# Scores on 64 array rows: even and odd heads in the two halves of TensorE, q and k projected transposed

## The diff under test

Every head has 64 rows of its own: 32 rows of two high parts, two rows for the maximum, 16 rows for the second product with a low part, the rest zero. The even head of a pair lies in rows 0 to 63, the odd one in rows 64 to 127, and each score product names only its half of the array; the two of a pair follow each other and write to different banks. The keys exist once. q and k are projected with features on the partitions (`qp`, `kp`, one batch ahead), split into high and low (`qk_high`, `qk_low`), and spread over the 128 rows by products with 0/1 matrices (`selq`, `selk`) that contract 32 rows. Values have jobs of their own (`v`). The maximum's rows are written by ScalarE for one pair of heads and by VectorE for the other. A group has five score jobs of 1024 columns in place of six of 896 and 768. GpSimd's stack copies and VectorE's per-tile splitting are gone.

```diff
-PART = 3 * HD
-MROW = 2 * PART
+HALF = P // 2
+MROW = 2 * HD
+LOW = MROW + 2
...
-    c[:, K_EVEN] = (p < PART) | (p == MROW) | (p == MROW + 1)
-    c[:, K_ODD] = ((p >= PART) & (p < MROW)) | (p == MROW + 2) | (p == MROW + 3)
+    c[:, K_ONE] = (p % HALF == MROW) | (p % HALF == MROW + 1)
+    c[:, K_PICK:K_PICK + 2 * HD] = p[:, None] % (2 * HD) == np.arange(2 * HD)[None, :]
...
-SCORES = [("a", (0,)), ("a", (1,)), ("b", (0, 1)), ("a", (2,)), ("a", (3,)), ("b", (2, 3))]
-EARLY = (0,)
+SCORES = [((0, 0, 0),), ((0, 1, 0), (0, 3, 3 * P)), ((1, 0, 0),), ((1, 1, 0), (1, 3, 3 * P)), ((0, 2, 0), (1, 2, 2 * P))]
...
+    names = [("gu", 0), ("selq", 0), ("selk", 0), ("v", 0), ("selq", 1), ("selk", 1), ("v", 1), ("gu", 1)]
...
-    names += [maxes[0][i] for i in range(len(MAXES)) if i not in EARLY] + [("gu", 2), ("mT", 0)]
+    names += maxes[0][:2] + [("selq", 2), ("selk", 2)] + maxes[0][2:4] + [("selq", 3), ("selk", 3)] + maxes[0][4:]
+    names += [("gu", 2), ("mT", 0)]
...
-        qs = sb("qs", [P, 2, PAIRS, P], f32r)
-        ks = sb("ks", [P, 2, PAIRS, P], f32r)
         QT = sb("QT", [P, PAIRS, S], f32r)
-        KT = [sb("KTe", [P, PAIRS, S], f32r), sb("KTo", [P, PAIRS, S], f32r)]
-        hT = [KT[0][:, 0:KH, :], KT[0][:, KH:2 * KH, :]]
+        KT = sb("KT", [P, PAIRS, S], f32r)
+        pick = sb("pick", [P, 4, P], f32r)
+        qk_high = sb("qk_high", [P, 2, KH, S], f32r)
+        qk_low = sb("qk_low", [P, 2, KH, S], f32r)
+        hT = [sb(f"hT_{part}", [P, KH, S], f32r) for part in ("high", "low")]
...
-                    if c == 0:
-                        for n in range(2):
-                            wait_drained(pe, ph, "kT", t, n)
+                    if i == 0:
+                        wait_drained(pe, ph, "selq", c)
+                        wait_drained(pe, ph, "selk", c)
                     z, keys = ps_of(ph, "max", c, i), (t + 1) * P
...
+                    n = len(heads) // 2
+                    stride = S // n if n > 1 else S
+                    for hh in heads:
+                        rows = slice(hh % 2 * HALF, hh % 2 * HALF + HALF)
+                        r, place = 2 * c + hh // 2, (hh - heads[0]) // 2
+                        o = hh % 2 * S + place * stride
+                        mm(z[:, o:o + keys], QT[rows, r, t * P:t * P + P], KT[rows, r, 0:keys], start=place == 0, stop=False)
+                    diagonal = z[:, :].rearrange("p (h n q) -> p h n q", h=2, n=n)[:, :, :, keys - P:keys]
+                    for h2 in range(2):
+                        last = mm(diagonal[:, h2, :, :], ident_b[:, :], tri_b[:, None, :].to_broadcast([P, n, P]),
                                   start=False, stop=True)
                     last.then_inc(filled[ph.slot("max", c, i)], 1)
...
+            def maxes_in_place(ph, b, c):
+                wait_drained(pe, ph, "mT", c)
+                pe.wait_ge(rows_copied, b * GROUPS + (c + 1))
             def scores(ph, c, which):
                 for i in which:
-                    part, heads = SCORES[i]
                     wait_free(pe, ph, "sT", c, i)
                     z = ps_of(ph, "sT", c, i)
...
+                    for r, kb, o in SCORES[i]:
+                        w = S - kb * P
+                        for h2 in range(2):
+                            rows = slice(h2 * HALF, h2 * HALF + HALF)
+                            last = mm(z[:, h2 * S + o:h2 * S + o + w], KT[rows, 2 * c + r, kb * P:kb * P + P], QT[rows, 2 * c + r, kb * P:S],
+                                      start=True, stop=True)
                     last.then_inc(filled[ph.slot("sT", c, i)], 1)
...
+            def projected(ph, w):
+                name = ("qp", "kp")[w]
+                wait_free(pe, ph, name)
+                z = ps_of(ph, name)
+                for m in range(KH):
                     steps = [(k, i, j) for i, j in PRODUCTS for k in range(KH)]
+                    o = w * H + m * P
                     for k, i, j in steps:
-                        last = mm(z[:, o:o + w], hT[j][:, k, t * P:t * P + P], wqkv_sb[i][:, k, o:o + w],
+                        last = mm(z[:, m * S:m * S + S], wqkv_sb[i][:, k, o:o + P], hT[j][:, k, :],
                                   start=(k, i, j) == steps[0], stop=(k, i, j) == steps[-1])
-                last.then_inc(filled[ph.slot("qkv", t)], 1)
+                last.then_inc(filled[ph.slot(name)], 1)
+            def picked(ph, w, c):
+                name = ("selq", "selk")[w]
+                wait_free(pe, ph, name, c)
+                z = ps_of(ph, name, c)
+                for i, part in enumerate((qk_high, qk_low)):
+                    for n in range(2):
+                        o = (2 * c + n) % 4 * 2 * HD
+                        last = mm(z[:, n * S:n * S + S], pick[o:o + 2 * HD, 2 * w + i, :], part[o:o + 2 * HD, w, c // 2, :],
+                                  start=i == 0, stop=i == 1)
+                last.then_inc(filled[ph.slot(name, c)], 1)
+            def vs(ph, i):
+                wait_free(pe, ph, "v", i)
+                z = ps_of(ph, "v", i)
+                for n in range(2):
+                    t = 2 * i + n
+                    steps = [(k, i, j) for i, j in PRODUCTS for k in range(KH)]
+                    for k, w, j in steps:
+                        last = mm(z[:, n * S:n * S + H], hT[j][:, k, t * P:t * P + P], wqkv_sb[w][:, k, 2 * H:3 * H],
+                                  start=(k, w, j) == steps[0], stop=(k, w, j) == steps[-1])
+                last.then_inc(filled[ph.slot("v", i)], 1)
...
-                qkv(ph, 2)
-                qkv(ph, 3)
+                else:
+                    pe.wait_ge(const_ready, 6)
+                    for name in ("qp", "kp"):
+                        wait_drained(pe, Phase("start"), name)
+                for i in range(2):
+                    picked(ph, 0, i)
+                    picked(ph, 1, i)
+                    vs(ph, i)
+                if shared:
+                    gate_up(ph, 1)
                 if not shared:
...
+                    pe.wait_ge(const_ready, 6)
+                maxima(ph, 0, range(2))
+                for c in (2, 3):
+                    picked(ph, 0, c)
+                    picked(ph, 1, c)
+                    maxima(ph, 0, range(2 * c - 2, 2 * c))
                 if shared:
                     gate_up(ph, 2)
                 negated_maxes(ph, b, 0)
                 for c in range(GROUPS - 1):
                     maxima(ph, c + 1, range(2))
-                    wait_drained(pe, ph, "mT", c)
-                    for i in range(6):
+                    maxes_in_place(ph, b, c)
+                    for i in range(len(SCORES)):
                         scores(ph, c, [i])
                         maxima(ph, c + 1, range(i + 2, min(i + 3, 6)))
-                    blocks = 1 if c == GROUPS - 2 else TB
+                    blocks = 1
                     if c > 0:
                         values(ph, b, c - 1, range(blocks))
                     negated_maxes(ph, b, c + 1)
-                    if blocks < TB:
+                    if c > 0:
                         values(ph, b, c - 1, range(blocks, TB))
-                wait_drained(pe, ph, "mT", GROUPS - 1)
+                maxes_in_place(ph, b, GROUPS - 1)
                 scores(ph, GROUPS - 1, range(3))
                 values(ph, b, GROUPS - 2)
-                scores(ph, GROUPS - 1, range(3, 6))
+                scores(ph, GROUPS - 1, range(3, len(SCORES)))
...
+            def projected(ph, w):
+                name = ("qp", "kp")[w]
+                wait_filled(act_e, ph, name)
+                go(qk_high[:, w, :, :], ps_of(ph, name)[:, :].rearrange("p (m q) -> p m q", m=KH), ACT.Copy,
+                   scale=HD ** -0.5 if w == 0 else 1.0).then_inc(qk_high_ready, 1)
+            def picked(ph, c):
+                wait_filled(act_e, ph, "selq", c)
+                go(QT[:, 2 * c:2 * c + 2, :], ps_of(ph, "selq", c)[:, :].rearrange("p (r q) -> p r q", r=2),
+                   ACT.Copy).then_inc(drained[ph.slot("selq", c)], 1)
+            def vs(ph, i):
+                wait_filled(act_e, ph, "v", i)
+                for n in range(2):
+                    last = go(V_heads[:, 2 * i + n, :, 0:HD], ps_of(ph, "v", i)[:, n * S:n * S + H].rearrange("p (h d) -> p h d", d=HD),
+                              ACT.Copy)
+                last.then_inc(drained[ph.slot("v", i)], 1)
...
-                    for r in range(2):
-                        o = P // 2 + r * (P // 4)
-                        last = go(QT[MROW:MROW + 4, 2 * c + r, :], ps_of(ph, "mT", c)[o:o + 4, 0:S], ACT.Copy)
+                    for h2 in range(2):
+                        o = h2 * HALF + MROW
+                        last = go(QT[o:o + 2, 2 * c, :], ps_of(ph, "mT", c)[h2 * 32:h2 * 32 + 2, 0:S], ACT.Copy)
                     last.then_inc(drained[ph.slot("mT", c)], 1)
...
+            def projected_low(ph, b, w):
+                name = ("qp", "kp")[w]
+                dve.wait_ge(qk_high_ready, b * 2 + (w + 1))
```

(111 more changed lines are left out.)

174 lines of the change are left out of this document (37 added, 137 removed).

## What the kernel has to compute

```python
x: (4, 512, 256);  NH, HD = 16, 16
x = layernorm(x)
q = (x @ w_q.T).reshape(b, s, NH, HD).transpose(0, 2, 1, 3)   # k, v alike
score = einsum('bhqd,bhkd->bhqk', q, k) / sqrt(HD)
score = where(causal mask, -inf, score)
o = einsum('bhqk,bhkd->bhqd', softmax(score), v)
x = x0 + layernorm(o.transpose(0, 2, 1, 3).reshape(b, s, H) @ w_o.T)
# then x + layernorm(inp + shared expert + top-4 of 32 experts)
```

## The kernel as it stood

| what | value |
|---|---|
| time, three runs | 599.5 us (597.22 to 599.89) |
| the profiled execution's span | 596.8 us |
| PE busy | 485.9 us (81%), 2880 products |
| PE weight loads | 368.6 us |
| DVE busy | 354.4 us (59%), 1052 instructions |
| ACT busy | 261.9 us (44%), 484 instructions |
| POOL busy | 195.4 us (33%) |
| HBM traffic | 94 GB/s over the span |

### One profiled run, no edit

The page is one execution under the profiler, slowest core; times in us unless marked ns, Lnnn a source line. Parts: engine busy times, 40 slices in busy tenths (PEclk is TensorE's granted clock), DMA queues, the critical chain, the costliest instruction groups (busy, mean ns, idle before and its releaser), DMA issues.

```text
span 596.8 us, 9210 instructions
## 1 busy us (share of the span) xinstructions
PE 485.9 (81%) x2880; PEld 368.6 (62%) x2880; DVE 354.4 (59%) x1052; ACT 261.9 (44%) x484; POOL 195.4 (33%) x276
## 2 busy tenths in 40 slices
PE   1997988499998989999899989997898888888000
PEld 1785647487666879666688866686685555555000
DVE  5565744739859766867774977566512333333097
ACT  3534662244874236578403677622323433333012
POOL 6102230100333721134460123371370444455333
PEclk9957999689999999999999999998798999999655
DMA  8950000000000210000011000012406999997654
GB/s 282 360 204 0 2 1 1 1 1 0 1 2 10 101 59 0 0 0 0 34 60 36 1 1 1 2 39 75 121 16 184 245 256 263 248 262 170 130 186 141
DMA packets 38655, 52.18 MB, mean 87 GB/s; under 512 B 4295, under 2 KB 29677, under 8 KB 38496
## 3 DMA queue, kind: packets, MB, share of 16 engines
q1 hardware_dynamic: 30944, 43.27, 23.2%
q0 software_dynamic: 7680, 8.53, 7.2%
HBM read 32.25 MB, written 24.12 MB: 94 GB/s over the span
## 4 chain that ended last, share of the span: by engine, by line
PE 35%; DMA 16%; DVE 13%; issue 10%; POOL 5%; ACT 2%; DVEq 0%; POOLq 0%; SPq 0%; ACTq 0%
DMA acc_dram<-act_sb,tok 14%; PE ps L517 8%; POOL slots_dram L435 5%; PE ps L557 5%; PE ps L581 5%; PE ps L604 3%; PE ps L593 3%; PE ps L730 2%; PE ps L537 2%; PE ps L630 2%; PE ps L559 2%; DVE stats L1044 1%; PE ps L635 1%; DMA slots_dram<-xn,slot 1%; PE ps L766 1%
## 5 line engine op out<-in xcount | busy, mean ns | idle before, releaser
L1179 DVE TENSOR_REDUCE mx<-ps 128x4 f32<-128x1024 f32 (+2 forms) x96 | 95.6, 1040 | 27.8 <-PE ps L559 27.6
L457 POOL TENSOR_SCALAR_AFFINE_SELECT probs<-probs 128x256 f32<-128x256 f32 x128 | 50.6, 408 | 148.8 <-ACT probs L885 134.4
L435 POOL DMA_INDIRECT slots_dram<-xn,slot x64 | 63.0, 985 | 37.6 <-issue 26.4
L484 POOL DMA_INDIRECT acc_dram<-act_sb,tok x32 | 49.6, 1550 | 62.2 <-DMA acc_dram<-act_sb,tok 46.2
L885 ACT ACTIVATE probs<-ps 128x896 f32<-128x896 f32 x64 | 57.5, 917 | 15.6 <-PE ps L581 13.5
L557 PE MATMUL ps<-KTe,QT 128*128 128x256 f32 (+3 forms) x128 | 48.0, 382 | 0.6 <-ACT KTo L864 0.6
L557 PE MATMUL ps<-KTo,QT 128*128 128x256 f32 (+3 forms) x128 | 47.5, 378 | 0.0
L559 PE MATMUL ps<-tri_b,ident_b 128*128 128x128 bf16 (+2 forms) x176 | 46.3, 263 | 0.0
L766 PE MATMUL ps<-probs,act_sb 128*128 128x352 f32 x128 | 44.8, 474 | 0.5 <-ACT act_sb L975 0.5
L593 PE MATMUL ps<-probs,V 128*32 128x128 f32 (+3 forms) x512 | 40.3, 452 | 2.7 <-POOL probs L457 2.7
L975 ACT ACTIVATE act_sb<-ps,wn_sb 128x128 f32<-128x128 f32 x64 | 19.8, 363 | 49.4 <-PE ps L759 49.3
(11 more groups left out here) (171 smaller groups left out, 1076.0 us busy)
## 6 DMA issues: line engine op xcount, KB each, us to landing
probs<-in_wgu SPq DMA_DIRECT2D x32, 352.0 KB, 4.0
probs<-in_wd SPq DMA_DIRECT2D x32, 192.0 KB, 4.6
slots_dram<-probs SPq DMA_DIRECT2D x1, 4352.0 KB, 20.2
OT<-slots_dram SPq DMA_DIRECT2D x32, 136.0 KB, 3.1
acc_dram<-probs SPq DMA_DIRECT2D x1, 2176.0 KB, 24.2
acc_dram<-probs SPq DMA_DIRECT2D x4, 512.0 KB, 3.1
probs<-acc_dram SPq DMA_DIRECT2D x4, 512.0 KB, 7.1
out<-probs SPq DMA_DIRECT2D x4, 512.0 KB, 3.0
```

The costliest lines, as they stand in the source:

```text
L435: nc.gpsimd.indirect_dma_start(slots_dram, bass.IndirectOffsetOnAxis(ap=slot[:, t, k:k + 1].bitcast(u32), axis=0), xn[:, t, :], None, boun ...
L457: last = nc.gpsimd.affine_select(out=v, in_=v, compare_op=ALU.is_ge, fill=nothing, base=0, pattern=[[0, 2], [1, P]], channel_multiplier=-1)
L484: nc.gpsimd.indirect_dma_start(acc_dram[r % 2], bass.IndirectOffsetOnAxis(ap=tok[:, r:r + 1], axis=0), y[:, r, :], None, compute_op=ALU.ad ...
L1179: v.tensor_reduce(mx[:, t, 4 * c + heads[0]:4 * c + heads[0] + n], z, AX, ALU.max).then_inc(drained[ph.slot("max", c, i)], 1)
```

## Forecast, written ahead of the run

TensorE was taken to bound attention rounds, then VectorE. Gains of 13 us in rounds and 17 us in preparation make 30 us, less 8 for new waits: 577 us, range 564 to 593.

## On the chip

Slower: a run takes 2.3% more time than it did.

The changed kernel takes 612.2 us (609.24 to 615.51, four runs) against 598.95 us of the kernel before: a ratio of 1.023, 95% interval 1.020 to 1.026. It is slower, where 577 us was forecast. Ratios leave out a run that lies over 1.5% above the fastest of the same kernel.

The account below looks back on a forecast made before the run.

Parts of the forecast that it names:

- the 8.3 us of PE: Attention round: TensorE's need falls from 10.00 us to some 8.3 once 64-row halves run together and stack transposes go.
- 1.7 were forecast: Scores and maxima of an attention round: pairing saves 0.42 us in each of four pair sets, 1.7 us.
- The rival named as strongest: Halves do not overlap; row copies add 19 us in all against 17 us won in preparation: 602 us; slower given 0.07.
- VectorE as the next limit: Attention round: VectorE then binds with 8.8 us of work, about 9.2 with semaphores; gain 0.8 us a round, 13 us.
- the round of 10.0 us: Ten microseconds from 156, one four-head attention round with TensorE busy throughout; sixteen such rounds were assumed.
- The preparation: Preparing q and k falls from 13.3 us to about 7.5, projections grow 4.2 to 5.7: net 4.3 us a batch, 17 us.

Follow-up runs that it names:

- bursts: Changed kernel plus rows of products without waits (128 rows, 64-row pairs, single halves, alternations) behind TensorE's last expert product; 722.8 us in one run.

## Looking back

### Why the prediction was wrong

The prediction took PE for the limit of the attention rounds (10.0 us busy of 10.0), expected it to need 8.3 us once products on 64 rows ran in pairs, left VectorE as the new limit at 9.2 us a round, added 4.3 us a batch from a cheaper preparation of q and k, and came to 577 us. The kernel took 612.2 us, against 598.95 before. The step that failed is the 8.3 us of PE. It priced every product at the full clock, and it put nothing down for the changes between 64-row and 128-row products. In the middle round of each batch the clock was 1.2 GHz throughout, and TensorE was busy for all of its 12.0 us.

**The main cause is that the attention rounds fell to 1.2 GHz, and that at this clock TensorE, with its changes of shape, needs 12.0 us for a round, more than VectorE's chain of 9.6 to 9.8.** The table gives rounds from one transposition of maxima to the next, in us with the granted clock: the three of the second batch, then the sum of all twelve, three in each batch, and of the three stretches between them.

| kernel | first | middle | last | twelve rounds | between |
|---|---|---|---|---|---|
| before | 9.1 (1.00) | 9.9 (1.00) | 8.6 (1.00) | 113.7 | 212.0 |
| changed | 10.2 (0.80) | 12.0 (0.50) | 10.1 (0.95) | 131.4 | 212.7 |
| changed, six whole idle products a round | 9.0 (1.00) | 9.3 (1.00) | 10.2 (1.00) | 118.7 | 223.0 |
| changed, six idle pairs a round | 8.9 (1.00) | 9.4 (1.00) | 10.3 (1.00) | 116.5 | 217.6 |
| changed, masks on 64 rows too | 10.1 (0.80) | 10.1 (0.53) | 9.8 (1.00) | 117.4 | 211.6 |
| changed, scores on 128 rows like the masks | 9.9 (1.00) | 9.1 (1.00) | 10.0 (1.00) | 117.4 | 205.2 |
| changed, scores on 128 rows, masks on 64 | 10.5 (1.00) | 9.7 (1.00) | 11.1 (1.00) | 127.1 | 208.6 |

The trace of the changed kernel is 13.2 us longer than the one before. It reaches its first transposed maxima 5.1 us earlier, loses 17.7 us in the twelve rounds and 0.7 us between them, and is as long behind them. The loss in the rounds needs the low clock and the changes of shape together, since taking away either one removes 13 to 15 of the 17.7 us:

- With idle products in PE's waits every change of shape is still made and work is added. Yet from the second batch on the rounds run at full clock, and the middle one takes 9.3 or 9.4 us in place of 12.0. At full clock, then, the changes do not set a round's length here. The whole kernel took 606.6 us with whole products and 602.9 with pairs, because the stretches between the twelve rounds, which hold idle products too, are 10.3 and 4.9 us longer than in the changed kernel.
- With the mask products alone brought to 64 rows the middle round takes 10.1 us at nearly the same low clock (0.53), and the whole kernel fell from 612.2 to 596.7 us.

What remains in the rounds goes with the longer chain of VectorE: with scores on 128 rows and all rounds from the second batch on at full clock, the twelve still take 3.7 us more than in the kernel before.

**A change of shape has a price that the sum did not have.** In bursts without any wait a 512-column product takes 0.23 us, a pair on the two halves 0.23 us, but the two in alternation 0.86 us in place of 0.46, 0.20 us for each change. The change put 64-row score products between the 128-row products that add the causal mask, which stayed as they were, some 14 changes a round. In the kernel each costs less than in the bursts: with scores on 128 rows and the clock near full, masks on 64 rows made TensorE's rounds 1.1 to 1.2 us busier, about 0.1 us for each of the 12 changes that this adds, and the kernel went from 589.4 to 605.0 us. With masks on 64 rows TensorE is busy 9.64 of 9.70 and 11.03 of 11.10 us in two of a batch's three rounds, so there its work sets the time. Nor do they eat all that pairing saves. At full clock the six `max` jobs (scores for the maxima, with their masks) and the score jobs of one round take 6.24 us in the changed kernel (first two lines, 0.33 us of it a wait) and 7.14 us in the kernel before:

```profile
167.10 0.51 PE L537 MATMUL ps<-KT,QT 64*128 64x256 f32 x4
173.34 1.06 PE L578 MATMUL ps<-probs,V 128*32 128x512 f32 x8
...
156.00 0.33 PE L557 MATMUL ps<-KTe,QT 128*128 128x256 f32 x1
163.14 2.14 PE L593 MATMUL ps<-probs,V 128*32 128x512 f32 x24
```

That is 0.9 us saved, where 1.7 were forecast. The profile does not show a change as idle time: in the alternation of pairs and whole products PE is counted busy for 34.40 of 34.40 us. The Trainium skill, "TensorEngine Tiling (Array Packing)", Key Properties, says "Changing tiling mode (not just tile) drains the TensorE"; the trace agrees, with 0.20 us in the bursts. Its next point, that tiles work in parallel, agrees too: 60 pairs took as long as 60 single products.

By differences of medians the 35 us between forecast and result are 15.5 us that came back with the masks on 64 rows, 7 us that came back when scores and masks both had 128, and 12 us (577 to 589.4) of terms that were too hopeful: VectorE's chain, the length of a round before, and the preparation. The first of them is not the changes of shape alone, as the clock rose with it from 0.83 to 0.89. By the ratios to the kernel before, which remove what differs between chips, unequal shapes cost 14 us with scores on 64 rows (1.023 less 0.9995) and 18 us with scores on 128 (1.014 less 0.984).

**The rival named as strongest was wrong in its mechanism and 10 us off in its time.** It had the halves not overlap, and 602 us. They do overlap: 60 pairs took 13.8 us, as did 60 single products.

**What lowers the clock is not settled.** From 44 to 400 us it was 0.83 in place of 0.96, some 120 us at 1.2 GHz in place of 28; gate-up products next to attention took 4.5 us in place of 2.9. It is not the 64-row shape alone: bursts of pairs, and of a single half, held 2.4 GHz, and so did alternation. Nor is it the changes of shape alone: put into the kernel with 128-row scores they left the clock at 0.96. It was lower in every kernel whose scores were halved (0.83, and 0.89 with most changes of shape gone) than in those with whole scores (0.96 and 0.97), and rose when six idle products a round were put into PE's waits, to 0.89 with whole products and 0.92 with pairs. That less streamed work lowers it fits these runs, but so does that PE waits more: the idle products add work and fill waits at once. In the changed kernel the clock fell behind a stretch in which PE was busy 2.18 of 4.00 us. Against the waits speaks the first round of the third batch with scores and masks on 64 rows, in which PE was busy only 5.52 of 9.49 us and the clock stayed at 1.00, though it fell in the round behind. Halving the rows of the scores cost 7.3 us where scores and masks had one shape (589.4 us with both on 128 rows, 596.7 with both on 64) and 7.2 us where their shapes differed (605.0 to 612.2); by the ratios 9 and 5 us. That this is all the clock's doing is argued from the clocks beside it and not shown alone.

**VectorE as the next limit was right, and its term was mis-sized.** Its chain repeats every 9.61 us at nearly full clock, not 9.2: the two copies of rows take 1.40 us together, not 1.2, and 0.80 us pass before the first maxima of the next group are ready, because TensorE multiplies probabilities by values in between, a wait that the sum did not have. The six reductions, 5.85 us in that round, were a little shorter than the 6.2 us put down, and negation with the wait for the transposed maxima took 1.56 us, where 1.4 were estimated. With scores and masks on 64 rows PE was busy only 7.96 of a round's 9.80 us. This agrees with a sentence of the Trainium skill, "TensorEngine Tiling (Array Packing)", PSUM Bottleneck, that tiling speeds up TensorE and not the emptying of PSUM: VectorE worked 8.17 of those 9.80 us. The gain was never there: at full clock the rounds of the kernel before take 8.6 to 9.9 us, 9.2 on average over the second batch, and the round of 10.0 us that the forecast started from was the longest of the three.

**The preparation was right in direction.** With scores on 128 rows and all else as changed, the kernel took 589.4 us, 1.6% below the kernel before (interval 0.9 to 2.3%). Its twelve rounds are 3.7 us longer than before, so the gain lies outside them. From the last transposed maxima of a batch to the first of the next, a stretch that also holds the fourth round and the shared expert, it needed 3.6, 2.4 and 0.8 us less than the kernel before, 2.3 us on average where 4.3 a batch were forecast, and the first batch reached that point 3.5 us earlier. This is the part of the change that pays, and the paired scores beside 128-row masks take it away again.

### What to carry to other kernels

Before products are moved to a part of the array's rows, write down the order of shapes that TensorE will see. A change of shape cost 0.13 to 0.20 us in bursts, beside 0.23 us for a 512-column product, and about 0.1 us in this kernel, so move all products of a loop, masks too, or none. Ask which engine limits the loop once TensorE is faster; where it is another, the saved time turns into idle time, and the clock may fall, as it did here, and slow the rounds and the stretches beside them. Work out the loop at the lower clock as well: here that was the time that counted. Read the granted clock next to the busy share, because a busy share of 100% can be a half-speed array or one that stands still between shapes. And take the length of a loop as the mean of its rounds, not from one of them.

### What the runs showed of the hardware

- Products on the upper and the lower 64 rows of the array with outputs in different banks run together without loss: 0.23 us for a pair of 512 columns each, the same as for one.
- Alternating 64-row and 128-row products of 512 columns cost 0.20 us for each change, and the profile counts TensorE busy meanwhile. From two 128-column masks back to 64 rows it cost 0.13 us.
- The clock fell to 1.2 GHz and stayed there through a round in which PE is shown busy 11.96 of 12.00 us. In the kernel with whole-row scores it stayed at 2.4 GHz through a round with PE busy 7.51 of 9.80 us. The busy time of a round does not tell its clock.
- Adding products that nobody uses made the kernel faster: with six whole products a round the ratio to the kernel before went from 1.023 to 1.012.
